# Constant rows filled on another engine and in wider memsets, and the first q/k loads issued in one block

## What was changed

- VectorE no longer sets group 0 of `q_ext` and `k_ext`; it sets `v_ext`, which GpSimd did before.
- GpSimd sets groups 0 and 1 in two memsets of twice the width after the second rstd, ahead of the third, and groups 2 and 3 in the same way after the last normalised chunk. Before, it set groups 1, 2 and 3 there, one group at a time, with `v_ext` between.
- SyncE issues the eight group-0 loads in one block behind chunk 2's stores. Before, it issued them in four pairs, one behind the stores of each of the chunks 2 to 5.
- The waits on `fixed_set` and `ones_set` are renumbered accordingly.

```diff
--- before.py
+++ after.py
@@ -192,7 +192,6 @@
         split_stored = [sem(f"split_stored{i}") for i in range(2)]
         fixed_set = sem("fixed_set")
         ones_set = sem("ones_set")
-        values_set = sem("values_set")
         wait_passed = sem("wait_passed")
         neg_step = sem("neg_step")
         qk_loaded = [sem(f"qk_loaded{g}") for g in range(G)]
@@ -385,24 +384,19 @@
                 .then_inc(ffn_w_loaded, 16)
 
 
-            def load_rows(b, g, p, what):
-
+            def load_group(b, g):
                 tokens = bass.ds(b * S, S)
-                for r in range(PAIR):
-                    heads, base = slice(g * HG + r, (g + 1) * HG, PAIR), r * ROWS
-                    if what == "q":
+                for p in range(PARTS):
+                    for r in range(PAIR):
+                        heads, base = slice(g * HG + r, (g + 1) * HG, PAIR), r * ROWS
                         sp.dma_start(q_ext[base + p:base + KS:PARTS, g, :, :].bitcast(F32),
                                      q_parts[:, :, heads, tokens].rearrange("a i h n -> (a i) h n")) \
                             .then_inc(qk_loaded[g], 16)
-                    else:
+                    for r in range(PAIR):
+                        heads, base = slice(g * HG + r, (g + 1) * HG, PAIR), r * ROWS
                         sp.dma_start(k_ext[base + p * PARTS * DK:base + (p + 1) * PARTS * DK, g, :, :].bitcast(F32),
                                      k_parts[heads, :, :, tokens].rearrange("h i c n -> (i c) h n")) \
                             .then_inc(qk_loaded[g], 16)
-
-            def load_group(b, g):
-                for p in range(PARTS):
-                    for what in ("q", "k"):
-                        load_rows(b, g, p, what)
 
             def load_max(g, n):
 
@@ -457,10 +451,9 @@
                 store_parts(c, c % 2)
                 if c == CPB:
                     sp.wait_ge(fixed_set, PAIR)
-                if c < CPB + 2 * PARTS:
-                    load_rows(0, 0, (c - CPB) // 2, "qk"[(c - CPB) % 2])
+                    load_group(0, 0)
+            sp.wait_ge(fixed_set, 2 * PAIR)
             for g in range(1, G):
-                sp.wait_ge(fixed_set, PAIR * (g + 1))
                 load_group(0, g)
             for par in range(2):
                 sp.wait_ge(split_stored[par], (1 + NC // 2) * STORES * 16)
@@ -543,21 +536,21 @@
             def set_rows(g):
 
                 for at, (ext, value) in enumerate(((q_ext, 0.0), (k_ext, 1.0))):
-                    nc.gpsimd.memset(ext[:, g, :, :].bitcast(F32), value).then_inc(fixed_set, 1)
-                    pool.wait_ge(fixed_set, PAIR * g + at + 1)
-
-            for c in range(3):
-                invert_std1(c, c % 2)
+                    nc.gpsimd.memset(ext[:, g:g + 2, :, :].bitcast(F32), value).then_inc(fixed_set, 1)
+                    pool.wait_ge(fixed_set, g + at + 1)
+
+            invert_std1(0, 0)
+            invert_std1(1, 1)
+            pool.wait_ge(rstd_ready, 2)
+            set_rows(0)
+            invert_std1(2, 0)
             with pool.Fori(0, NC // 2 - 2) as i:
                 for par in range(2):
                     invert_std1(i * 2 + par + 3, 1 - par)
             invert_std1(NC - 1, (NC - 1) % 2)
             pool.wait_ge(rstd_ready, NC)
             pool.wait_ge(xn_ready, NC * TPC)
-            set_rows(1)
-            nc.gpsimd.memset(v_ext[:], 1.0).then_inc(values_set, 1)
-            for g in range(2, G):
-                set_rows(g)
+            set_rows(2)
 
             def fill_values(slot, g, tiles):
 
@@ -565,7 +558,7 @@
                                       tiles[:, :, g * HG * DK:(g + 1) * HG * DK].rearrange("p t (h i) -> p t h i", h=HG)) \
                     .then_inc(v_ext_ready, 1)
 
-            pool.wait_ge(values_set, 1)
+            pool.wait_ge(ones_set, 1)
             pool.wait_ge(v_psum_free, 2 + NC)
             fill_values(0, 0, v_all[:, 0:ST, :])
 
@@ -862,7 +855,7 @@
                     mm = turn_max(slot, 0, 1)
                 mm.then_inc(max_scores, 1)
             pe.wait_ge(max_taken, LEAD_N)
-            pe.wait_ge(fixed_set, PAIR * G)
+            pe.wait_ge(fixed_set, 2 * PAIR)
 
             def o_project(c):
                 pe.wait_ge(a_ready, c + 1)
@@ -1029,8 +1022,7 @@
             v.sem_inc(y_ready, 1)
 
 
-            for ext, value in ((q_ext, 0.0), (k_ext, 1.0)):
-                nc.vector.memset(ext[:, 0, :, :].bitcast(F32), value).then_inc(fixed_set, 1)
+            nc.vector.memset(v_ext[:], 1.0).then_inc(ones_set, 1)
             nc.vector.memset(max_parts[:], MASKED).then_inc(ones_set, 1)
 
             def tile(c, t):
@@ -1125,7 +1117,7 @@
                 if turn:
                     split_max(slot, turn_slot, group)
 
-            v.wait_ge(ones_set, 1)
+            v.wait_ge(ones_set, 2)
             for number, u in enumerate(LEAD_UNITS):
                 if number == LEAD_N - len(EARLY_UNITS):
                     join_max(0, number)
```

## The computation

```
h = (x - mean(x)) / sqrt(var(x) + 1e-5)
q, k, v = h @ q_w, h @ k_w, h @ v_w            # 16 heads x 8
p = softmax(causal(q @ k.T / sqrt(8)))
x = x + concat_heads(p @ v) @ o_w
h = layernorm(x)
x = x + silu(h @ sg) * (h @ su) @ sd + sum_e coef_e * (silu(h @ eg_e) * (h @ eu_e)) @ ed_e
```

## Baseline

| | |
|---|---|
| time, median of 3 (lowest to highest) | 656.53 us (656.17 to 658.25) |
| the profiled execution: time, span | 656.17 us, 654.5 us |
| busy: PE, DVE, ACT, POOL | 601.5, 501.1, 383.3, 158.3 us |
| granted TensorE clock, mean | 0.958 |
| DVE busy, 15 to 35 us into the span | 19.34 of 20 us |
| leading score units start (TensorE) | 44.15 us |
| TensorE clock 1.00 until | 45 us |
| TensorE clock 0.50 | 50 to 85 us |

### Its profile

The page is one execution under the profiler, slowest core; times in us unless marked ns, Lnnn a source line. Parts: engine busy times, 40 slices in busy tenths (PEclk is TensorE's granted clock), DMA queues, the critical chain, the costliest instruction groups (busy, mean ns, idle before and its releaser), DMA issues.

```text
span 654.5 us, 13554 instructions
## 1 busy us (share of the span) xinstructions
PE 601.5 (92%) x4436; PEld 305.8 (47%) x4436; DVE 501.1 (77%) x769; ACT 383.3 (59%) x469; POOL 158.3 (24%) x343
## 2 busy tenths in 40 slices
PE   4878899999998899999899999699988799999997
PEld 2543444444444344453344444344433366666664
DVE  6959868888887688888678888588862287777774
ACT  1630257777776567767577777567768644444441
POOL 4280013222222122222212222122214211111110
PEclk9995589999999799999999999899999999999999
DMA  8699003032130203303122130300051003111001
GB/s 205 257 348 165 5 2 80 5 74 59 24 76 15 68 13 67 74 10 74 40 42 61 20 76 14 77 6 10 13 167 43 10 27 101 43 45 47 15 17 33
DMA packets 32517, 41.33 MB, mean 63 GB/s; under 512 B 6352, under 2 KB 21584, under 8 KB 32400
## 3 DMA queue, kind: packets, MB, share of 16 engines
q1 hardware_dynamic: 32464, 40.59, 25.5%
HBM read 25.10 MB, written 15.47 MB: 62 GB/s over the span
## 4 chain that ended last, share of the span: by engine, by line
PE 77%; DVE 10%; issue 5%; ACT 4%; DMA 2%; POOL 1%; SPq 0%; DVEq 0%; POOLq 0%; ACTq 0%
PE ps L795 30%; PE ps L834 22%; DVE max_parts L1100 7%; PE ps L978 5%; PE ps L980 5%; PE ps L990 5%; PE ps L818 4%; ACT probs_long L703 3%; DMA k_parts<-qk_split 1%; PE ps L873 1%; PE ps L972 1%; PE ps L889 1%; DVE qk_split L1059 1%; PE ps L803 1%; PE ps L882 1%
## 5 line engine op out<-in xcount | busy, mean ns | idle before, releaser
L1100 DVE TENSOR_REDUCE max_parts<-ps 128x2 f32<-128x1024 f32 (+4 forms) x320 | 350.7, 1116 | 72.8 <-PE ps L795 58.3
L703 ACT ACTIVATE probs_long<-ps 128x1024 f32<-128x1024 f32 (+2 forms) x288 | 269.2, 953 | 153.2 <-PE ps L795 151.8
L795 PE MATMUL ps<-k_ext,q_ext 62*128 62x128 f32 (+3 forms) x1152 | 154.9, 342 | 20.5 <-issue 6.9
L795 PE MATMUL ps<-q_ext,k_ext 64*128 64x512 f32 (+3 forms) x768 | 150.5, 419 | 11.9 <-DVE max_parts L1100 7.7
L608 POOL TENSOR_SCALAR_AFFINE_SELECT probs_long<-probs_long 128x256 f32<-128x256 f32 x192 | 77.1, 409 | 330.7 <-ACT probs_long L703 330.6
L834 PE MATMUL ps<-probs_long,v_ext 128*32 128x512 f32 (+3 forms) x1280 | 150.3, 542 | 0.1
L795 PEld LDWEIGHTS ps<-k_ext,q_ext 62*128 62x128 f32 x1152 | 99.9, 198 | 85.0 <-ACT probs_long L703 30.9
L795 PEld LDWEIGHTS ps<-q_ext,k_ext 64*128 64x128 f32 x768 | 68.3, 188 | 138.6 <-DVE max_parts L1100 77.5
L729 ACT ACTIVATE silu<-ps 128x512 f32<-128x512 f32 x40 | 23.9, 597 | 53.0 <-PE ps L980 53.0
L990 PEld LDWEIGHTS ps<-down_w,act 128*128 128x128 f32 x320 | 40.4, 192 | 8.5 <-issue 7.7
L990 PE MATMUL ps<-down_w,act 128*128 128x128 f32 x320 | 42.7, 276 | 0.1
(11 more groups left out here) (94 smaller groups left out, 384.6 us busy)
## 6 DMA issues: line engine op xcount, KB each, us to landing
q_ext<-q_parts SPq DMA_DIRECT2D x64, 128.0 KB, 3.5
k_ext<-k_parts SPq DMA_DIRECT2D x64, 128.0 KB, 4.0
q_parts<-qk_split SPq DMA_DIRECT2D x8, 512.0 KB, 3.5
k_parts<-qk_split SPq DMA_DIRECT2D x8, 512.0 KB, 4.4
x_all<-L_attn_X SPq DMA_DIRECT2D x8, 256.0 KB, 4.4
o_dram<-o_sb SPq DMA_DIRECT2D x64, 32.0 KB
o_in<-o_dram SPq DMA_DIRECT2D x8, 256.0 KB, 3.2
linv_in<-linv_dram SPq DMA_DIRECT2D x8, 256.0 KB, 3.6
```

The source lines that it names most:

```text
L703: nc.scalar.activation(heads.rearrange("p (s r) n -> p r s n", r=PAIR), slot_banks(slot, len(pairs) * (hi - lo)) .rearrange("p r (s n) -> ...
L795: mm = nc.tensor.matmul(ps[:, to:to + hi - lo], left_of[rows, g, s, left_at * P:(left_at + 1) * P], right_of[rows, g, s, lo:hi], start=sta ...
L1100: return nc.vector.tensor_reduce(to, scores, axis=AX.X, op=ALU.max)
```

## Forecast, written ahead of the run

Bounds in turn: VectorE in layernorm and projection chunks, landing of split q/k stores, VectorE's score maxima. Last split some 3 to 6 us later, so 656.5 + 4.5 = 661.0 us, range 658.0 to 663.5.

## On the chip

Change in run time: +1.1%.

| | before | changed |
|---|---|---|
| median, us (lowest to highest, 6 executions each) | 657.98 (656.17 to 661.32) | 665.70 (663.11 to 668.87) |
| ratio to before, 95% interval | | 1.0113 [1.007, 1.0156] |
| span of the profiled execution, us | 654.5 | 665.8 |
| last split ends, first score maximum starts, us | 44.10, 44.70 | 53.82, 54.42 |

The changed kernel is slower by 1.1%, some 7.4 us. In the profiled execution the first score maximum starts 9.72 us later, and some 50 us on, at 98 us, the same maximum of both kernels is still 9.6 us apart: the loss is made before the softmax starts.

The account below looks back on a forecast made before the run.

Parts of the forecast that it names:

- the chain that the forecast used: From chunk 3's store: store, split of chunk 5, store, split of chunk 7; VectorE's score maxima wait for the last split.
- the opening gains nothing: VectorE loses two 1.8 us memsets and receives one, but its next real work waits for x until 12.18.
- the third rstd slips by about 2.5 us: On GpSimd, third rstd, started at 13.66 before, waits for memsets ending near 16.3; VectorE, order fixed, slips with it.
- 7.3 us of memset: Two double-width memsets on GpSimd, starting after the second rstd, ended at 9.39, or slightly sooner, and ending near 16.3.
- the block moves chunk 3's store to 36 to 38 us: On the DMA-issuing queue, three more load pairs, about 5.4 us, plus the 2.5 us slip delay its issue from 30.12.
- 5.4 less 1 to 2: Three more load pairs ahead of chunk 3's store cost about 5.4 us; cheaper issues in a row may return 1 to 2.
- with no loads in between, both store landings on the chain fall to 3 to 4.4 us: Store landings before the splits of chunks 5 and 7, 4.37 and 5.28 us before, shorten, giving back 1 to 4 us.
- its 3 to 6: Net delay of the last split, some 3 to 6 us, moving everything behind it; later groups' loads and v_ext have slack.
- the rival that had it end earlier relative to the work: Loads issue in about 4 us, later stores land in 3, TensorE's half-clock ends relatively earlier: about 655 us; faster 0.08.

## Afterwards

### Why the prediction was wrong in size and right in direction

The forecast was 661.0 us (658.0 to 663.5), 4.5 us slower; measured were 665.7, a ratio of 1.0113 [1.007, 1.0156], some 7.4 us.

**The main cause.** The score units, and with them everything behind, start when the last chunk's q and k are split, and that split came late for two nearly additive reasons. The two wide memsets on GpSimd kept the third chunk's rstd back, and VectorE's normalisations with it: alone 3.93 us. The eight loads issued in one block kept chunk 3's stores back: alone 2.07 us. The table has the start of the first score maximum, each from one profiled execution. "Early memsets alone" is the changed kernel with the loads spread again, "chunk 1 not shut out" has besides chunk 1's normalisations as SCALAR_TENSOR_TENSOR, and "the block of loads alone" is the kernel before with the eight loads in a row.

| kernel | first maximum, us | later by | time ratio |
|---|---|---|---|
| before | 44.70 | | |
| with the early memsets alone | 48.63 | 3.93 | 1.0038 [0.9997, 1.008] |
| early memsets, chunk 1 not shut out | 47.34 | 2.64 | 1.0056 [1.0023, 1.0089] |
| with the block of loads alone | 46.77 | 2.07 | 1.0065 [1.0027, 1.0103] |
| the whole change, two executions | 51.33; 54.42 | 6.63; 9.72 | 1.0105, 1.0113 |

3.93 + 2.07 = 6.00 of 6.63 us. The ratios of the two parts, 0.38% and 0.65%, add up to 1.03%. Their intervals overlap, and that of the early memsets includes no loss, so the split between the parts rests on the traces. In executions at the same mean granted clock, 0.956, the kernel before took 656.1 to 657.8 us (12 of them), the early memsets alone 659.5 and 659.8, the whole change 663.1 (one).

The second execution of the changed kernel can be added up along the chain that the forecast used. Chunk 2's k store went out 4.21 us later, the block put 2.83 us more ahead of chunk 3's, its landing grew by 1.52 and the next one on the chain fell by 1.87: together 6.69 of the 6.63 us.

**Right: the opening gains nothing.** With one memset in place of two, VectorE took chunk 0's statistics two microseconds earlier, at 3.59 us, and nothing came of it, as the rest of x still landed after 12 us (chunk 2's statistics waited for it until 12.3 and 12.7 us in the two kernels where VectorE was free).

**The step that failed first: the third rstd slips by about 2.5 us.** It slipped by 3.9 (13.66 to 17.57). The sum counted 7.3 us of memset as work in GpSimd's order, which was close (8.87 to 15.98), and took VectorE to run on beside it. VectorE did not: the TENSOR_SCALAR normalisations of chunk 1 stood from 8.85 to 16.1 us, two let through as each memset ended. Four SCALAR_TENSOR_TENSOR with the same inputs beside the same memsets took 1.14 us, and with them, and the loads spread, the third rstd started at 16.22, a slip of 2.6 us, which is the forecast's. The Trainium skill, "SBUF — State Buffer", section "Who interferes with whom", says that VectorE's two-port modes, which tensor_scalar and copy can enter, share a port pair with GpSimd, and that the second to issue blocks fully until the first ends. The traces agree: a tensor_scalar of 0.17 us took 2.37 beside a memset; the copy of 0.27 us right behind it took 2.36, which may be its place in the order. The same section of the Trainium skill says that an instruction with two SBUF inputs contends only with a GpSimd instruction that reads SBUF; that fits the unblocked form, since a memset only writes. The price of chunk 1's blocking was 1.29 us of the 3.93. The other 2.64 us are the third rstd's place behind the memsets, or the blocking of its own input, a tensor_scalar that ended with the second memset too; no run separates these.

**Right in sum, by other terms: the block moves chunk 3's store to 36 to 38 us.** It went out at 37.16 and 38.18 in two executions, against 30.12. More of that came from the late start, 4.2 to 5.2 us where the forecast had 2.5. Less came from issue, 2.8 us where it had 5.4 less 1 to 2: the eight loads went out in 5.3 us, not in the 7.2 us that four pairs at 1.8 us make.

**Failed: with no loads in between, both store landings on the chain fall to 3 to 4.4 us.** Only the second did: 3.41 us against 5.28. The first rose from 4.37 to 5.9 and, with the block alone, to 5.56; with the loads spread it stayed at 4.55. The loads that no longer stood between the stores all stood ahead of this one in the queue. These two steps are where the 4.5 us went wrong: the slip was 1.4 us more than forecast and this landing 1.5 to 2.9 us. (The forecast's own terms, 2.5 and 5.4 less 1 to 4 and less 1 to 2, span 1.9 to 5.9 us, not its 3 to 6.) The median landing of all k stores fell from 4.4 to 3.5 us while the one that counted grew. The Trainium skill, "DMA: Bandwidth & Descriptors", section "Two DMAs through the same engine are not ordered", says that within one queue of one DMA engine descriptors start in order; the 5.9 us agree with a store that follows a megabyte of loads.

**Not in the sum: TensorE's clock.** In one profiled execution of the changed kernel the granted clock was 0.57 on average from 45 to 50 us (it fell from 1.00 to the lower level, 0.50, at 45.7), and chunk 7's projection, which the late splits had put on the chain, took 5.5 us; in another it stood at 1.00 and the projection took 2.9. Four filler matmuls in the gap before it gave a first maximum at 51.34 us, no better than the 51.33 without them. The stretch at 0.50 lasted 41 us in the kernel before (46.0 to 86.9 us) and in the second of these executions (50.2 to 91.2). It began 4.3 us later while the first maximum came 6.6 us later, so a little of the rival that had it end earlier relative to the work did happen, without making up for the delay.

**And the base.** The forecast added to 656.5 us; the kernel before had a median of 657.98 over six executions and 658.17 over 25, from 652.9 to 662.4. So about 1.5 us of the miss of 4.7 us is in the base, and about 3 us in the delay.

**Open.** Removing chunk 1's blocking moved the trace (chunk 2's k store from 30.8 to 29.2 us) but gave no resolved gain in time: 1.0100 against 1.0113 and 1.0105 with the block of loads, 1.0056 against 1.0038 with the loads spread. A kernel with the third rstd ahead of the early memsets was not run. Why the clock falls at 45.7 us in one execution of the changed kernel and at 50.2 in the other was not found.

### What to carry to other kernels

Before work is moved to GpSimd because it "has room", look at which form of instruction VectorE runs in those microseconds: here a memset of 3.5 us held a TENSOR_SCALAR of 0.17 us until the memset's own end, 2.37 us. Splitting or delaying the memset, or another form of instruction, is then worth a trial; only the last was tried here. A transfer without haste, put ahead of one that a buffer waits for on the same queue, costs that one a later issue and a longer landing (3.05 and 1.2 us here, with the block alone); ask of each store what it releases. And profile twice before an excess is explained: here the clock in one stretch was 0.57 in one execution and 1.00 in the next of the same kernel.

### What the runs showed of the hardware that was not expected

- A TENSOR_SCALAR in VectorE ended with the GpSimd memset that it met (2.37 us for 0.17, and 3.61 for 0.34), and a COPY behind it as well (2.36 us for 0.27), while SCALAR_TENSOR_TENSOR, batch-norm statistics and their aggregation did not wait for it.
- TensorE idled for 3.0 and 2.9 us before chunk 7's projection in the two executions of the changed kernel, from 43.34 and from 42.31 us; the granted clock was 0.50 in the projection after the first gap and 1.00 after the second.
- Early in the span the granted clock reads 1.00, but chunk 0's four wide matmuls took 3.62 us where later chunks' take 1.88; the length of this slow opening differed between executions of the same kernel (3.62 and 3.05 us), and chunk 2's k store went out 1.0 us later in the slower one. The traces of the two have no record of the clock before 21.8 and 19.5 us, so the 1.00 in the opening is no reading.
